# Latent attention: normalisation on GpSimd, ScalarE's copies before its exponentials, projections in every second step

## The chip, the cores and the metric

One core of a Trainium2 chip. The metric is the device time of one execution in microseconds (us); less is better.

## What is computed

Two transformer layers on 4 x 256 tokens of width 256. Only the first layer's attention (latent attention, 16 heads) is touched by the change:

```python
q_a = hidden_states @ q_a_w.T
q = rmsnorm(q_a, q_a_ln_w) @ q_b_w.T            # 16 heads, 128 plain + 64 rotary columns each
q_nope, q_pe = (q[..., :NOPE], q[..., NOPE:])
ckv_full = hidden_states @ kv_a_w.T             # 64 latent + 64 rotary columns
kv = rmsnorm(ckv, kv_a_ln_w) @ kv_b_w.T
k_nope, v = (kv[..., :NOPE], kv[..., NOPE:])
q_pe = q_pe * cos + rotate_half(q_pe) * sin
scores = jnp.einsum('bhqd,bhkd->bhqk', query, key_s) * SCALE      # causal
probs = jax.nn.softmax(scores.astype(jnp.float32), axis=-1)
attn = jnp.einsum('bhqk,bhkd->bhqd', probs, v)
return attn @ o_w.T
```

After it come a mixture of experts with a shared expert, then a second attention and a ternary feed-forward. Products are made to nearly full precision from a rounded high part and a low part (what the rounding left) of each operand, three matmuls for one (`three`, L184 to L186). So nearly every result is copied twice: ScalarE writes the high part, VectorE or GpSimd the low part.

## The kernel before

`latent_attention` (L489) has one hand-written program for each engine. The heads are taken in 8 pairs; a **unit** is one head on one of the 4 batches, so there are 64 units, 8 in a pair. Every engine runs the same loop over steps, `for step in STEPS` (L666, L746, L833), GpSimd one over pairs (L862), and in a step it works for units of different age. Semaphores alone tie the engines together, and each engine takes its instructions in order.

What a unit u passes through: `scores` (TensorE, 6 matmuls into `s_ps`), `mask` (VectorE, `sm` and the row minimum `least`, L685 and L688), `exp` (ScalarE, two activations in place in `sm`, L772 and L774, with the row sums), `invert` (VectorE, reciprocal `rs`, L695), `norm` (ScalarE, two activations to `pn`, L781 and L782), `turn` (TensorE, 3 transposes into `t_ps`, L636), `probs_hi` and `probs_lo` (ScalarE `pth` L788, VectorE `ptl` L712), `context` (TensorE, 4 matmuls into `c_ps`, L647), `context_hi` and `context_lo` (ScalarE `cxh` L793, VectorE `cxl` L707), `output` (TensorE, 6 matmuls into `o_ps`), and once in two units `add_out` (VectorE, into `XR`, L702).

Beside the units each pair needs **auxiliary work**. Two folds of weights (`x_ps` from `pk`, L598 and L603; then high and low parts: `wqh`/`wql` L809 and L739, `wvh`/`wvl` L814 and L743). The rotary weights are split too (`rotary_hi` L800, `rotary_lo` L857). And four **projections** of queries ("pieces", 5 matmuls of 512 columns each). A piece is multiplied with sine and cosine on VectorE (`st` L726, `qt` L728), half of it is moved to other partitions by two DMAs of SyncE (`bt` from `st`, L568), added on GpSimd (L873), and split (`qh` ScalarE L823, `ql` GpSimd L876). `LEAD = 7` puts this work 7 steps ahead of the units that use it. `aux(step + LEAD)` runs the folds at places 0 and 1 of 8 and pieces at places 2, 3, 5 and 6. `Routing.part` (VectorE) computes the experts' rows in ten small parts during the first steps, GpSimd scatters the rows (L891), splits half an expert's weights in each of pairs 3 to 6 (L884), and SyncE loads experts' weights (`load_w1`), the last `SPARE = 2` of them after the last `ql`.

The orders in one step, which the change touches (u is the unit, n = step + 7):

```text
TensorE  scores(u=step), output(step-4), turn(step-2), context(step-3), aux(n)
VectorE  mask(step-1), fold or scale(n-1), add_out (odd steps), invert(step-1), probs_lo(step-2), context_lo(step-3), routing
ScalarE  norm(step-2), rotary, fold(n-1), queries_hi(n-3), exp(step-1), probs_hi(step-2), context_hi(step-3)
```

Of the kernel before, what the change touches and what calls it, by code (L numbers as in the profile page):

```python
# [21 lines left out]
P = 128  # L22
# [462 lines left out]
SPARE = 2  # L485
# [3 lines left out]
def latent_attention(L):  # L489
# [4 lines left out]
    with ExitStack() as ctx:  # L494
        pk, pk_landed = L.pk, L.pk_landed

# [3 lines left out]
        qt = [L.within(f"qt{i}", [P, CH], F32, spare + 16 * P + CH * i) for i in range(2)]  # L500

        st = [L.within(f"st{i}", [P, CH], F32, spare + 16 * P + CH * (2 + i)) for i in range(2)]
        wvh = [L.sb(f"wvh{i}", [P, 2, D], F32R, ctx=ctx) for i in range(3)]
        wvl = [L.sb(f"wvl{i}", [P, 2, D], F32R, ctx=ctx) for i in range(3)]
        qh = [L.sb(f"qh{i}", [P, 2, T], F32R, ctx=ctx) for i in range(2)]
        ql = [L.sb(f"ql{i}", [P, 2, T], F32R, ctx=ctx) for i in range(2)]
        bt = [L.sb(f"bt{i}", [P, CH], ctx=ctx) for i in range(2)]
# [9 lines left out]
        rs = [L.sb(f"rs{i}", [P, 2], ctx=ctx) for i in range(2)]  # L517
# [16 lines left out]
        NAUX = AUX * PAIRS  # L534
# [17 lines left out]
        with nc.Block() as block:  # L552

            @block.sync
            def _(sp):
# [25 lines left out]
            def _(pe):  # L581
                def aux(n):
                    p, i = n // AUX, n % AUX
                    if i > 1 and i not in PIECE:
                        return
                    out = x_ps[n % 2]
                    if i in (2, 3):
                        pe.wait_ge(w_lo, 2 * p + i - 1)
                    else:

                        wait(pe, scaled, 4 * p + {0: 0, 1: -1, 5: 2, 6: 1}[i])
                    w = pk
                    if i == 0:
                        pe.wait_ge(pk_landed, 16 * (p + 1))
                        for k in range(2):
                            for h in range(2):
                                c = K_NOPE + h * 2 * P + k * P
                                mm = nc.tensor.matmul(out[:, (2 * k + h) * CKV:(2 * k + h + 1) * CKV], w[:, c:c + P],  # L598
                                                      w[:, K_KB + h * CKV:K_KB + (h + 1) * CKV],
                                                      start=True, stop=True, skip_group_check=True)  # L600
                    elif i == 1:
                        for h in range(2):
                            mm = nc.tensor.matmul(out[:, h * D:(h + 1) * D], w[:, K_VB + h * P:K_VB + (h + 1) * P],  # L603
                                                  w[:, K_OW + h * D:K_OW + (h + 1) * D],
                                                  start=True, stop=True, skip_group_check=True)
                    else:
                        c, j = PIECE[i]
                        if i == 2:
                            pe.wait_ge(w_lo, 2 * p + 1)
                            pe.wait_ge(pe_lo, p + 1)  # L610
                        x, m = slice(c * CH, (c + 1) * CH), slice(j * P, (j + 1) * P)
                        wh, wl = wqh[p % 2], wql[p % 2]
                        three(nc, out[:], wh[:, 0, m], wl[:, 0, m], L.q0h[:, x], L.q0l[:, x], True, False)
                        nc.tensor.matmul(out[:], wh[:, 1, m], L.q1s[:, x], start=False, stop=False,
                                         skip_group_check=True)
                        mm = nc.tensor.matmul(out[:], wl[:, 1, m], L.q1s[:, x], start=False, stop=True,
                                              skip_group_check=True)
                    mm.then_inc(aux_done, 1)
# [34 lines left out]
                def output(u):  # L653
# [6 lines left out]
                    for r in range(2):  # L660
                        q = slice(r * P, (r + 1) * P)
                        mm = three(nc, o_ps[:, r, :], cxh[u % 2][:, q], cxl[u % 2][:, q],
                                   wvh[p % 3][:, h, :], wvl[p % 3][:, h, :], h == 0 and r == 0, h == 1 and r == 1)
                    mm.then_inc(out_done, 1)

                for step in STEPS:  # L666
                    if 0 <= step < U:
                        scores(step)
                    if 0 <= step - 4 < U:
                        output(step - 4)  # L670
                    if 0 <= step - 2 < U:
                        turn(step - 2)
                    if 0 <= step - 3 < U:
                        context(step - 3)
                    if 0 <= step + LEAD < NAUX:
                        aux(step + LEAD)

            @block.vector
            def _(dve):
# [34 lines left out]
                def aux_scale(n):  # L714

                    p, i = n // AUX, n % AUX
                    if i not in PIECE:
                        return
                    c, j = PIECE[i]
                    dve.wait_ge(aux_done, 6 * p + {2: 3, 3: 4, 5: 5, 6: 6}[i])  # L720
                    a, b, rows = 4 * p + 2 * c + j, 2 * p + c, rope_rows(j)
                    src = x_ps[n % 2][:].rearrange("p (b s) -> p b s", b=2)
# [4 lines left out]
                    wait(dve, q_lo, a - 1)  # L727
                    nc.vector.tensor_mul(qt[a % 2][:].rearrange("p (b s) -> p b s", b=2), src, tab).then_inc(scaled, 1)  # L728

                def aux_fold_lo(n):  # L730
                    p, i = n // AUX, n % AUX
                    if i >= 2:
                        return
                    dve.wait_ge(w_hi, 2 * p + i + 1)
                    if i == 0:
                        src = x_ps[n % 2][:, 0:4 * CKV].rearrange("p (k h c) -> p k h c", k=2, h=2)
                        hi = wqh[p % 2][:, :, 0:4 * CKV].rearrange("p k (j c) -> p k j c", c=CKV)[:, :, 0:4:3, :]
                        lo = wql[p % 2][:, :, 0:4 * CKV].rearrange("p k (j c) -> p k j c", c=CKV)[:, :, 0:4:3, :]
                        nc.vector.tensor_sub(lo, src, hi).then_inc(w_lo, 1)  # L739
                    else:  # L740
                        src = x_ps[n % 2][:].rearrange("p (h d) -> p h d", h=2)
                        wait(dve, out_done, 8 * (p - 2))
# [3 lines left out]
                for step in STEPS:  # L746
# [9 lines left out]
                    if 0 <= step - 2 < U:  # L756
                        probs_lo(step - 2)
# [1492 lines left out]
```

## Time and profile before

| | us |
|---|---|
| median of 3 runs | 692.32 (690.33 to 695.11) |
| the profiled execution: its time | 691.36 |
| its span, first to last instruction | 689.6 |
| latent attention: from the first scores to the last output | 54.4 to 283.6 |
| TensorE, VectorE, ScalarE, GpSimd busy, share of the whole span | 85%, 72%, 65%, 52% |

Times of rows are counted from the span's start. A busy TensorE is not one at its peak, because the ends of its matmuls are modelled and overlap the next ones; the distance from start to start says more. A number in brackets behind a row is the idle time of that engine just before it, with what ended it.

### The profile page before, as it was taken

The numbers are of one execution on the slowest core, as the hardware profiler recorded it, in microseconds if no ns is written. First come the engines' busy times: TensorE is split into PE (matmuls) and PEld (weight loads), VectorE is DVE, ScalarE is ACT, GpSimd is POOL, SyncE is SP. The second block draws the span as 40 slices with busy tenths as digits, with TensorE's granted clock in tenths as the row PEclk, the third lists the DMA queues.
The fourth block names the chain that finished last, engine by engine and source line by source line (L and its number), as shares of the span: only waits on it lengthen the run. The fifth ranks groups of instructions, "written<-read, shape, count | busy, mean of one in ns | idle before, by whom it ended". The sixth has DMA issues, their size and how long they took to land. (4 is left out here: it accounts for less than half of the span.)

```text
span 689.6 us, 13182 instructions
## 1 busy us (share of the span) xinstructions
PE 583.2 (85%) x3766; PEld 517.7 (75%) x3766; DVE 497.3 (72%) x1549; ACT 446.5 (65%) x1240; POOL 360.7 (52%) x309
## 2 busy tenths in 40 slices
PE   3676799999999997489979897889948998889896
PEld 3655688888888887368868776678845897789886
DVE  5665878778768776487546544998755655899996
ACT  2625688787888888495545553633233863899995
POOL 0305245464655552044657756555347786775753
PEclk9868999999999999799999999999989999999999
DMA  9133223322342013145754773110108990034000
GB/s 296 69 137 126 66 93 89 135 77 93 102 129 89 28 28 146 53 147 168 237 192 156 278 253 108 39 30 24 32 1 272 121 154 19 1 47 63 17 17 17
DMA packets 45878, 71.56 MB, mean 104 GB/s; under 512 B 4336, under 2 KB 34928, under 8 KB 45296
## 3 DMA queue, kind: packets, MB, share of 16 engines
q1 hardware_dynamic: 44272, 66.53, 33.7%
q0 software_dynamic: 1536, 4.20, 1.9%
q8 instruction: 32, 0.52, 0.3%
q14 instruction: 38, 0.31, 0.2%
HBM read 51.04 MB, written 15.47 MB: 96 GB/s over the span
## 5 line engine op out<-in xcount | busy, mean ns | idle before, releaser
L1295 POOL TENSOR_TENSOR rw2l<-raw,rw2h 128x1024 fp32r<-128x1024 f32 x23 | 57.0, 2478 | 80.4 <-ACT rw2h L1214 80.4
L1856 POOL TENSOR_TENSOR pn<-ex,rs 128x384 f32<-128x384 f32 x64 | 52.8, 827 | 37.9 <-DVE rs L1791 37.8
L873 POOL TENSOR_TENSOR qt<-qt,bt 64x512 f32<-64x512 f32 x32 | 41.3, 1290 | 53.0 <-DMA bt<-st 51.6
L876 POOL TENSOR_TENSOR ql<-qt,qh 128x512 fp32r<-128x512 f32 x32 | 41.1, 1286 | 48.3 <-ACT qh L823 48.3
L184 PE MATMUL o_ps<-wvh,cxh 128*128 128x256 f32 x128 | 40.6, 318 | 21.0 <-DVE cxl L707 20.8
L1214 ACT CAST rw2h<-raw 128x1024 fp32r<-128x1024 f32 x23 | 24.2, 1050 | 36.6 <-PE rd_ps L186 24.7
L184 PEld LDWEIGHTS o_ps<-wvh,cxh 128*128 128x128 f32 x128 | 24.2, 189 | 29.6 <-DVE cxl L707 29.6
L712 DVE TENSOR_TENSOR ptl<-t_ps,pth 128x384 fp32r<-128x384 f32 x64 | 35.6, 557 | 11.7 <-ACT pth L788 9.8
L1741 ACT ACTIVATE ex<-sm,nm 128x256 f32<-128x256 f32 x64 | 33.0, 516 | 11.2 <-DVE nm L1786 10.8
L1679 PE MATMUL t_ps<-ident,pn 128*128 128x128 f32 x192 | 32.8, 280 | 8.9 <-DVE ptl L1796 8.0
L772 ACT ACTIVATE sm<-sm,least 128x128 f32<-128x128 f32 x64 | 25.7, 401 | 20.8 <-DVE least L688 20.4
L1796 DVE TENSOR_TENSOR ptl<-t_ps,pth 128x384 fp32r<-128x384 f32 x64 | 35.5, 555 | 1.4 <-ACT pth L1750 1.1
L186 PE MATMUL o_ps<-wvh,cxl 128*128 128x256 f32 x128 | 36.5, 285 | 0.0
L185 PE MATMUL o_ps<-wvl,cxh 128*128 128x256 f32 x128 | 36.3, 284 | 0.0
L184 PE MATMUL rd_ps<-rw2h,ath 128*128 128x256 f32 x92 | 26.7, 290 | 10.9 <-DVE y L1267 9.5
L1693 PE MATMUL c_ps<-pth,vz 128*128 128x256 f32 (+1 forms) x128 | 34.6, 292 | 0.0
L695 DVE RECIPROCAL rs<-sums 128x2 f32<-128x2 f32 x64 | 10.1, 158 | 33.3 <-ACT sm L774 33.3
L1404 ACT ACTIVATE sg<-g_ps 128x512 f32<-128x512 f32 x16 | 9.6, 598 | 37.6 <-PE g_ps L186 37.5
L788 ACT CAST pth<-t_ps 128x384 fp32r<-128x384 f32 x64 | 29.6, 462 | 6.6 <-PE t_ps L636 6.6
L636 PE MATMUL t_ps<-ident,pn 128*128 128x128 f32 x192 | 32.4, 278 | 1.3 <-ACT pn L782 1.2
L1750 ACT CAST pth<-t_ps 128x384 fp32r<-128x384 f32 x64 | 30.8, 481 | 3.3 <-PE t_ps L1679 1.2
L782 ACT ACTIVATE pn<-sm,rs 128x256 f32<-128x256 f32 x64 | 31.9, 498 | 0.0
(334 smaller groups left out, 2491.6 us busy)
## 6 DMA issues: line engine op xcount, KB each, us to landing
raw<-in_w SPq DMA_DIRECT2D x23, 512.0 KB, 3.8
raw<-in_w SPq DMA_DIRECT2D x8, 1024.0 KB, 5.1
pk<-in_pairs SPq DMA_DIRECT2D x8, 832.0 KB, 4.7
bt<-st SPq DMA_DIRECT2D x64, 64.0 KB, 2.0
qs<-heads SPq DMA_DIRECT2D x6, 512.0 KB, 16.7
kz<-heads SPq DMA_DIRECT2D x24, 128.0 KB, 11.3
expert_rows<-zero SPq DMA_DIRECT2D x1, 2944.0 KB, 15.4
xg<-expert_rows SPq DMA_DIRECT2D x23, 128.0 KB, 2.9
```

The costliest lines, as they stand in the source:

```text
L184: nc.tensor.matmul(out, wh, xh, start=start, stop=False, skip_group_check=True)
L185: nc.tensor.matmul(out, wh, xl, start=False, stop=False, skip_group_check=True)
L186: return nc.tensor.matmul(out, wl, xh, start=False, stop=stop, skip_group_check=True)
L712: nc.vector.tensor_sub(ptl[u % 2][:], t_ps[u % 2][:, 0:3 * P], pth[u % 2][:]).then_inc(pt_lo, 1)
L873: nc.gpsimd.tensor_add(qt[a % 2][rows, :], qt[a % 2][rows, :], bt[b % 2][rows, :]).then_inc(q_added, 1)
L876: nc.gpsimd.tensor_sub(ql[p % 2][:, j, c * CH:(c + 1) * CH], qt[a % 2][:], qh[p % 2][:, j, c * CH:(c + 1) * CH]).then_inc(q_lo, 1)
L1295: nc.gpsimd.tensor_sub(w2l[i % 3][:], raw2[i % 3][:], w2h[i % 2][:]).then_inc(w2_lo, 1)
L1679: mm = nc.tensor.transpose(t_ps[u % 2][:, i * P:(i + 1) * P], pn[u % 3][:, part * P:(part + 1) * P], L.ident[:])
L1693: mm = nc.tensor.matmul(c_ps[g % 2][:, k * P:S], v, part[u % 3][:, k * S:S + k * P], start=(h % 4 == 0 and k == 0 and i == 0), stop=(h % 4 ...
L1741: nc.scalar.activation(ex[i][:, 0:S], sm[u % 2][:, 0:S], ACT.Exp, bias=nm[i][:, 0:1], accum_out=sums[i][:, 0:1])
L1796: nc.vector.tensor_sub(ptl[u % 3][:], t_ps[u % 2][:, 0:LIVE], pth[u % 3][:]).then_inc(pt_lo, 1)
L1856: nc.gpsimd.tensor_mul(pn[u % 3][:].rearrange("p (i c) -> p i c", c=P), ex[u % 4][:, 0:LIVE].rearrange("p (i c) -> p i c", c=P), rs[u % 4] ...
```

## The change

1. `norm` leaves ScalarE. GpSimd does it as one multiply of 128x384 (`rs` gets a third column, so `invert` becomes two reciprocals). GpSimd's program becomes a loop over steps like the others.
2. The units get one step more from scores to output: turn(step-3), context(step-4), output(step-5), and with them probs and context copies.
3. ScalarE takes the older units' copies first and the exponentials last; VectorE takes `probs_lo` and `context_lo` ahead of `invert`, and `add_out` moves to even steps.
4. Pieces are at places 0, 2, 4 and 6 of 8 (TensorE runs them in odd steps), the fold for the values at 1, that for the queries of the next pair at 5. `queries_hi` and `queries_lo` come 4 places behind, the add 3.
5. `qt` gets four buffers for two. `STEPS` begins three steps earlier; the ten routing parts now lie in the ten steps before unit 0. `SPARE = 3`: three experts' weights are loaded after the last `ql`.

The orders after it:

```text
TensorE  scores(step), output(step-5), turn(step-3), context(step-4), aux(n)      (piece when step is odd)
VectorE  mask(step-1), fold or scale(n-1), add_out (even), probs_lo(step-3), context_lo(step-4), invert(step-1), routing
ScalarE  probs_hi(step-3), context_hi(step-4), fold and rotary, queries_hi(n-4) (odd), exp(step-1), expert_hi
GpSimd   norm(step-2), add (n-3, even), queries_lo (n-4, odd), rotary_lo, expert half, scatters
```

```diff
-SPARE = 2
+SPARE = 3
-        qt = [... for i in range(2)]
+        qt = [... for i in range(4)]
-        rs = [L.sb(f"rs{i}", [P, 2], ctx=ctx) for i in range(2)]
+        rs = [L.sb(f"rs{i}", [P, 3], ctx=ctx) for i in range(2)]
-        PIECE = {2: (0, 0), 3: (0, 1), 5: (1, 0), 6: (1, 1)}
-        STEPS = range(-LEAD, U + 5)
+        HEAD = 3
+        PIECE = {0: (0, 0), 2: (0, 1), 4: (1, 0), 6: (1, 1)}
+        FOLD_V, FOLD_Q = 1, 5
+        STEPS = range(-LEAD - HEAD, U + 6)
...
# SyncE
-                        wait(sp, q_added, a - 3)
+                        wait(sp, q_added, a - 1)
-                        if a % 4 == 1 and p + 1 < PAIRS:
+                        if a % 4 == 0 and p + 1 < PAIRS:
...
# TensorE
-                    if 0 <= step - 4 < U:
-                        output(step - 4)
-                    if 0 <= step - 2 < U:
-                        turn(step - 2)
-                    if 0 <= step - 3 < U:
-                        context(step - 3)
+                    if 0 <= step - 5 < U:
+                        output(step - 5)
+                    if 0 <= step - 3 < U:
+                        turn(step - 3)
+                    if 0 <= step - 4 < U:
+                        context(step - 4)
...
# VectorE
-                    nc.vector.reciprocal(rs[u % 2][:], sums[u % 2][:]).then_inc(inverted, 1)
+                    nc.vector.reciprocal(rs[u % 2][:, 0:2], sums[u % 2][:])
+                    nc.vector.reciprocal(rs[u % 2][:, 2:3], sums[u % 2][:, 1:2]).then_inc(inverted, 1)
...
+                    if 0 <= step - 5 < U and step % 2 == 0:
+                        add_out((step - 5) // 2)
+                    if 0 <= step - 3 < U:
+                        probs_lo(step - 3)
+                    if 0 <= step - 4 < U:
+                        context_lo(step - 4)
                     if 0 <= step - 1 < U:
                         invert(step - 1)
-                    if 0 <= step - 2 < U:
-                        probs_lo(step - 2)
-                    if 0 <= step - 3 < U:
-                        context_lo(step - 3)
...
# ScalarE
-                    if 0 <= step - 2 < U:
-                        norm(step - 2)
...
+                    if 0 <= step - 3 < U:
+                        probs_hi(step - 3)
+                    if 0 <= step - 4 < U:
+                        context_hi(step - 4)
+                    if folded_q(n - 1) is not None:
+                        fold_q_hi(n - 1)
+                        if n > 0:
+                            rotary_hi(folded_q(n - 1))
+                    if folded_v(n - 1) is not None:
+                        fold_v_hi(n - 1)
+                    if piece(n - 4):
+                        queries_hi(n - 4)
                     if 0 <= step - 1 < U:
                         exp(step - 1)
-                    if 0 <= step - 2 < U:
-                        probs_hi(step - 2)
-                    if 0 <= step - 3 < U:
-                        context_hi(step - 3)
...
# GpSimd
+                def norm(u):
+                    pool.wait_ge(inverted, u + 1)
+                    wait(pool, turned, u - 1)
+                    nc.gpsimd.tensor_mul(pn[u % 2][:].rearrange("p (i c) -> p i c", c=P),
+                                         ex[u % 2][:].rearrange("p (i c) -> p i c", c=P),
+                                         rs[u % 2][:].unsqueeze(2).broadcast_to([P, 3, P])).then_inc(normed, 1)
```

## Rows read from the trace of the kernel before

**Rows 1.** Busy time by stretch: start:end, length, PE PEld DVE ACT POOL, clock, DMA share, GB/s.

```profile
87.58:250.65 163.07, 152.62 (x1105) 140.67 (x1104) 126.25 (x420) 135.73 (x429) 88.50 (x71) 1.00 0.28 89
250.65:283.60 32.95, 25.70 (x195) 23.28 (x193) 20.06 (x74) 23.60 (x78) 8.06 (x7) 1.00 0.24 84
```

**Rows 2.** TensorE in order of time: start, us, engine, line, operation, idle before.

```profile
179.78 0.39 PE L184 MATMUL o_ps<-wvh,cxh 128*128 128x256 f32 x1 [0.74 <-DVE cxl L707]
...
181.10 0.44 PE L647 MATMUL c_ps<-ptl,c 128*128 128x128 f32 x2
...
182.53 0.28 PE L184 MATMUL s_ps<-keh,qh 128*128 128x256 f32 x1
...
184.76 0.39 PE L184 MATMUL x_ps<-q0h,wqh 128*128 128x512 f32 x1
...
185.91 0.28 PE L184 MATMUL s_ps<-koh,qh 128*128 128x256 f32 x1
```

**Rows 3.** Waits between 100 and 250 us: who for whom, us, times, longest.

```profile
DVE rs L695 <- ACT sm L774: 22.2, 20, 1.9
```

**Rows 4.** ScalarE in order of time, of three steps.

```profile
90.97 0.61 ACT L823 CAST qh<-qt 128x512 fp32r<-128x512 f32 x1
...
179.67 0.57 ACT L814 CAST wvh<-x_ps 128x512 fp32r<-128x512 f32 x1
180.31 0.40 ACT L772 ACTIVATE sm<-sm,least 128x128 f32<-128x128 f32 x1
...
181.11 0.18 ACT L774 ACTIVATION_READ_ACCUMULATOR sm<-sm,least 128x1 f32 x1
...
181.59 0.37 ACT L793 CAST cxh<-c_ps 128x256 fp32r<-128x256 f32 x1
181.85 0.41 ACT L781 ACTIVATE pn<-sm,rs 128x128 f32<-128x128 f32 x1
182.16 0.50 ACT L782 ACTIVATE pn<-sm,rs 128x256 f32<-128x256 f32 x1
```

**Rows 5.** VectorE in order of time: a step with scale and add_out, the next one's beginning.

```profile
247.25 0.28 DVE L685 CUSTOM_DVE_ANT_0 sm<-s_ps,consts 128x128 f32<-128x128 f32 x1
...
249.23 0.68 DVE L702 TENSOR_TENSOR XR<-o_ps,XR 128x512 f32<-128x512 f32 x1
...
250.35 0.42 DVE L707 TENSOR_TENSOR cxl<-c_ps,cxh 128x256 fp32r<-128x256 f32 x1
250.68 0.28 DVE L685 CUSTOM_DVE_ANT_0 sm<-s_ps,consts 128x128 f32<-128x128 f32 x1
...
252.43 0.14 DVE L695 RECIPROCAL rs<-sums 128x2 f32<-128x2 f32 x1
```

**Rows 6.** Second attention, one line each: duration ns min/median/max, first and last start.

```profile
L1791 DVE RECIPROCAL rs<-sums x64: 136/142/148, 584.0 to 679.5; 128x1 f32<-128x1 f32 x64
...
L1856 POOL TENSOR_TENSOR pn<-ex,rs x64: 823/827/829, 584.2 to 679.7; 128x384 f32<-128x384 f32 x64
```

**Rows 7.** GpSimd in order of time.

```profile
77.64 1.31 POOL L876 TENSOR_TENSOR ql<-qt,qh 128x512 fp32r<-128x512 f32 x1 [1.32 <-ACT qh L823]
...
179.06 2.38 POOL L884 TENSOR_TENSOR w1l_all<-raw,w1h_all 128x1024 fp32r<-128x1024 f32 x1
181.72 0.98 POOL L891 DMA_INDIRECT expert_rows<-xn,rows  x1 [0.28 <-POOL w1l_all L884]
183.01 0.96 POOL L891 DMA_INDIRECT expert_rows<-xn,rows  x1 [0.30 <-issue]
```

**Rows 8.** The first pair: VectorE and ScalarE in order of time.

```profile
54.43 0.69 DVE L728 TENSOR_TENSOR qt<-x_ps,consts 128x512 f32<-128x512 f32 x1 [2.54 <-POOL ql L876]
...
77.58 0.23 DVE L473 TENSOR_TENSOR rt<-rt,before 128x64 f32<-128x64 f32 x1
77.72 1.31 DVE L474 TENSOR_TENSOR rt<-rt,before 128x64 f32<-128x64 f32 x1
...
80.92 0.40 ACT L772 ACTIVATE sm<-sm,least 128x128 f32<-128x128 f32 x1 [3.36 <-DVE least L688]
```

More of the change, by code:

```diff
@@ L581, in _, with fold_q @@
             def _(pe):
+                def fold_q(q, out):
+                    pe.wait_ge(pk_landed, 16 * (q + 1))
+                    wait(pe, scaled, 4 * (q - 1) + 2)
+                    for k in range(2):
+                        for h in range(2):
+                            c = K_NOPE + h * 2 * P + k * P
+                            mm = nc.tensor.matmul(out[:, (2 * k + h) * CKV:(2 * k + h + 1) * CKV], pk[:, c:c + P],
+                                                  pk[:, K_KB + h * CKV:K_KB + (h + 1) * CKV],
+                                                  start=True, stop=True, skip_group_check=True)
+                    mm.then_inc(aux_done, 1)
@@ L582, in aux @@
                 def aux(n):
-                    p, i = n // AUX, n % AUX
-                    if i > 1 and i not in PIECE:
+                    if n % AUX not in BANK:
                         return
[L586 to L617, printed above, removed]
@@ L618, in aux @@
-                    mm.then_inc(aux_done, 1)
+                    out = x_ps[BANK[n % AUX]]
+                    if folded_q(n) is not None:
+                        fold_q(folded_q(n), out)
+                    if folded_v(n) is not None:
+                        fold_v(folded_v(n), out)
+                    if piece(n):
+                        project(*piece(n), out)
                 def scores(u):
@@ L662, in output @@
                         mm = three(nc, o_ps[:, r, :], cxh[u % 2][:, q], cxl[u % 2][:, q],
-                                   wvh[p % 3][:, h, :], wvl[p % 3][:, h, :], h == 0 and r == 0, h == 1 and r == 1)
+                                   wvh[p % WV][:, h, :], wvl[p % WV][:, h, :], h == 0 and r == 0, h == 1 and r == 1)
                     mm.then_inc(out_done, 1)
@@ new lines, in fold_v_hi @@
+                def fold_v_hi(n):
+                    p = folded_v(n)
+                    act.wait_ge(aux_done, order(n))
+                    wait(act, out_done, 8 * (p - WV + 1))
+                    src = x_ps[1][:].rearrange("p (h d) -> p h d", h=2)
+                    nc.scalar.copy(wvh[p % WV][:], src).then_inc(w_hi, 1)
+                def queries_hi(n):
+                    p, c, j, a = piece(n)
+                    act.wait_ge(q_added, a + 1)
+                    wait(act, scored, 8 * (p - 1))
+                    nc.scalar.copy(qh[p % 2][:, j, c * CH:(c + 1) * CH], qt[a % 4][:]).then_inc(q_hi, 1)
@@ new lines, in _ @@
+                issued = 0
+                rotary_lo(0)
+                for step in STEPS:
+                    n, p = step + LEAD, step // 8
+                    if 0 <= step - 2 < U:
+                        norm(step - 2)
+                        pool.wait_ge(normed, step - 1)
+                    if piece(n - 3):
+                        rotate(n - 3)
+                    if piece(n - 4):
+                        queries_lo(n - 4)
+                    if folded_q(n - 2) is not None and n > 0:
+                        rotary_lo(folded_q(n - 2))
+                    if step % 8 == 5 and 3 <= p < 3 + 2 * EARLY:
+                        early((p - 3) // 2, (p - 3) % 2)
+                    if step % 8 == 4 and 0 <= p < PAIRS:
+                        if p == 1:
+                            pool.wait_ge(L.xs_clear, 16)
+                            pool.wait_ge(L.routing.routed, 1)
+                        for i in range(scatters(p), scatters(p + 1)):
+                            nc.gpsimd.indirect_dma_start(
+                                L.xs, bass.IndirectOffsetOnAxis(ap=L.rows[:, i // NT, i % NT:i % NT + 1], axis=0),
+                                L.xn[:, i % NT, :], None).then_inc(L.scattered, 16)
+                        issued = scatters(p + 1)
```

202 lines of the change are left out of this document (99 added, 103 removed).

## The prediction

> **What bounds the kernel now.** I read the page's busy shares first, then busy time by stretch, then the waits, and last the engines' instructions in order of time, because only these show what a step waits for. The change lies in latent attention alone. From the scores of unit 8 to those of unit 56, six pairs, it takes 163.07 us, 27.2 us a pair, 6.8 us for two steps; TensorE counts as busy for 152.62 us of it at full clock, ScalarE for 135.73, VectorE for 126.25, GpSimd for 88.50 [rows 1]. The reader should see that three engines are nearly full, so that none alone sets the pace.
>
> The order of time shows the pace. A step without auxiliary work needs 2.23 us of TensorE (182.53 to 184.76), a piece 1.15 us more (184.76 to 185.91) [rows 2]. So a pair of 8 steps with 4 pieces needs 8 x 2.23 + 4 x 1.15 = 22.4 us, and with the two folds, which I bound by nothing and by a piece each, 22.4 to 24.7 us. The measured 27.2 us are 2.5 to 4.8 us above that. The rest is waiting in front of `output`, as in the row with 0.74 us behind `cxl` [rows 2]. What makes `cxl` late is VectorE standing in `invert` for the exponentials: 22.2 us of waiting in 20 cases between 100 and 250 us [rows 3]. That the exponentials are late has to do with what ScalarE does ahead of them.
>
> **The change, part by part.**
>
> *Norm to GpSimd.* ScalarE loses two activations of 0.41 and 0.50 us a unit [rows 4]. GpSimd gains 0.83 us a unit, priced by the same multiply in the second attention [rows 6]; VectorE gains one reciprocal of 0.14 us [rows 6]. The normalised unit is turned two steps later, so GpSimd's time is off the path as long as GpSimd isn't late.
>
> *GpSimd's load.* Per pair: 8 norms (6.6 us), 8 instructions of a piece like `ql` at 1.3 us (10.5 us), two or three scatters 1.29 us apart, and in pairs 3 to 6 one expert half of 2.38 us [rows 7]; the rotary split is at most one more of 1.3 us. That is 21 to 25 us, under any pair time that I find below. But scatters and expert half fall in two successive steps, 8p+4 and 8p+5: 2.6 or 3.9 us and then 2.4 us on top of 2.1 us a step. With a norm due about every 3.6 us GpSimd gets 2 to 3 us behind and has about 2.5 us of slack. I take 1 us in all for it (0 to 8 us).
>
> *The new order, which decides.* I follow the queues from the end of `context` in an odd step s.
> 1. ScalarE is held by `cxh(s-4)` until that context is done. Then come `queries_hi`, as every odd step has a piece there, and only then exp(s-1). `cxh` takes 0.26 us to the next start, `qh` 0.61 us, the two activations with the last sum read 0.98 us (180.31 to 181.29) [rows 4]: 1.85 us.
> 2. VectorE has `invert(s-1)` as its last instruction of step s, so it stands there until then. Everything of step s+1 is queued behind it, and this is an even step, with mask, the piece's two multiplications, add_out, `ptl` and at last `cxl(s-3)`. Before, the same instructions with one reciprocal among them took 247.25 to 250.77, 3.52 us; the other parity of piece has 1.75 us instead of 1.98 for mask and multiplications [rows 5], so 3.29 to 3.52 us, and 0.14 us for the second reciprocal.
> 3. TensorE needs `cxl(s-3)` for the output of step s+2, and from this output to the end of the context in that step it takes 1.76 us (179.78 to 181.54) [rows 2].
>
> Three or four handovers at 0.04 us (the gap that I read between an end and the start that it released, an estimate) add 0.15 us. So two steps take 1.85 + 3.4 + 0.14 + 1.76 + 0.15 = 7.3 us; as `qh` and the second reciprocal are counted whole, while their successors start a little before they end (as `cxh`'s does, 0.26 against 0.37 us), I take 7.15 us, with 7.0 and 7.4 us as ends. Before it was 6.8 us. TensorE, which needs 2 x 2.23 + 1.15 = 5.6 us for the two steps, stands some 1.5 us before each odd step's output. Relief of ScalarE doesn't shorten this chain: norm isn't on it, the pieces' copy and the exponentials are, one behind the other, and VectorE's heaviest step comes wholly after them.
>
> *Folds.* They too sit between `cxh` and exp in odd steps. The one for values adds 0.57 us, or 0.47 from start to start [rows 4]; that for the queries with `rotary_hi` is two copies of 128x256 like `cxh`, 0.26 us each. So about 0.5 us a fold, 11 of them between units 8 and 56.
>
> *Sum for units 8 to 56.* 24 times two steps at 7.15 is 171.6 us, the folds add 5.5: 177.1 against 163.07, that is +14 us (+10.5 at 7.0, +20 at 7.4).
>
> *The first pair.* Here something is won. `qt` with two buffers made VectorE wait 2.54 us for the low part of an older piece, and a routing part made exp wait 3.36 us for its mask [rows 8]; both go, since there are four buffers and the parts now run while VectorE waits for the first pieces. On the other side TensorE now runs the next pair's first fold ahead of unit 0 and must await that pair's weights, which sets unit 0 back; no row prices this, so I bound it by nothing and by 6 us (both gains lost), and take the middle. That gives 2.54 + 3.36 - 3 = 3 us won at unit 8; I take -3.5 us, as the routing parts had more such waits than the one shown (-6 to +1).
>
> *The end.* After unit 56 there are no pieces but for two late copies, and the same chain without them costs 7.15 - 0.6 - 1.3 = 5.3 us for two steps; that wins about 1 us, the additional step of the pipeline costs about 2.5. I take +1.5 us (0 to +3). The third expert load after the last `ql` is hidden by the rest of the attention: its DMA share is 0.24 of 33 us now [rows 1], and there is room for half as much again.
>
> *Shared port.* Two equal VectorE instructions with both operands in SBUF took 0.23 and 1.31 us [rows 8]; the long one ran beside a GpSimd instruction from 77.64 to 78.95 [rows 7]. So GpSimd's added work could stretch VectorE's: if it held up one instruction in each two steps by a norm's 0.83 us, 24 x 0.83 = 20 us more. The instructions of the loop have one operand in PSUM, though, and the reciprocals of the second attention never took over 0.148 us beside the same multiply [rows 6], so I add nothing. The Trainium skill (SBUF — State Buffer, Who interferes with whom) says that a VectorE instruction with two SBUF inputs contends with a GpSimd one that reads SBUF, and one with at most one such input doesn't. By that rule, the trace agrees, the sum stays.
>
> **Total.** 14 - 3.5 + 1.5 + 1 for GpSimd = +13 us, and 1 us for slips that the chain doesn't hold: 691.4 + 14 = 705.4 us against the profiled execution's 691.36. The median is 1 us higher, so I say 706 us.
>
> **The rivals.**
> - *TensorE becomes the bound, faster.* It would be so if the exponentials weren't tied to the context of the same step, or VectorE were early enough. For it speaks that ScalarE loses a quarter of its work and that units get a step more. Then a pair takes at most 24.7 us, six pairs 148, -15 us, with start and end -2: about 675 us; with `cxl` still late in steps without a piece, up to 683. It decides where two steps cost under 6.5 us, 0.65 less than I add up. Against it: every term is a measured duration in a strict queue. Chance 0.13.
> - *The chain costs what the old pace does, no change.* If overlaps take 0.3 us more off the two steps than I allow (6.85 us), the folds are half hidden, and the first pair gains 3.5 us: +1.2 +2.8 -3.5 +2.5 = +3, 692 to 698 us. Chance 0.11.
> - *GpSimd late.* If a burst isn't caught up within a pair, each of pairs 3 to 6 loses 2.5 us more: 716 us. It decides where GpSimd's lag after step 8p+5 exceeds the slack of 2.5 us. Chance 0.04. The shared port holding up VectorE, or the granted clock falling to its half because TensorE pauses 1.5 us in every 7, gives as much or more: 0.02 together; against the clock speaks that it stayed at 1.00 from 250.65 to 283.60 with TensorE busy 78% [rows 1].
> - *My forecast*, 701 to 712 us: 0.70.
>
> **How the numbers follow.** About 1% (6.9 us) is what a measurement of this kernel tells from no change. Slower by more holds the forecast and GpSimd's case: 0.76; within 1% 0.11; faster 0.13. The range leaves out the faster case and the far end of the last: 694 to 716 us.
>
> **What would show it.** Right: between units 8 and 56 two steps take 7.0 to 7.4 us; TensorE's `o_ps` waits for `cxl` over 1 us in odd steps and never in even ones; VectorE's reciprocal waits 0.5 us or more for the exponentials in odd steps; ScalarE's busy share falls and idle time appears in front of `cxh`; GpSimd's norm isn't what `t_ps` waits for. Wrong: if `o_ps` hardly waits and pairs take 25 us, the tie of exp to `cxh` is no bound; if `t_ps` waits for `pn`, GpSimd is; if VectorE's `ptl` and `cxl` grow beyond 0.6 us, the port is.

## The result, and the profile after

| | before | after |
|---|---|---|
| median, us | 692.12 (4 runs, 690.33 to 695.11) | 705.95 (4 runs, 700.62 to 708.44) |
| ratio | | 1.0181, 95% interval 1.0132 to 1.0230 |
| the profiled execution: time / span | 691.36 / 689.6 | 708.44 / 706.6 |
| busy share of TensorE, VectorE, ScalarE, GpSimd | 85, 72, 65, 52% | 83, 70, 57, 59% |
| scores of unit 8 at | 87.58 | 81.62 |
| units 8 to 56 (scores to scores) | 163.07 | 178.81 |
| scores of unit 56 to the start of the last output's last matmul | 32.7 | 36.3 |
| from there to the end of the span | 406.3 | 409.9 |

The kernel became 1.8% slower, 706 us as forecast. The stages of the attention give -6.0, +15.7 and +3.6, together +13.4 us, against +13.8 between the medians. The last row's +3.6 us is no part of it: but for the third expert load the code there is the same, the variants below, which have that load too, take 403 to 410 us there, and the profiled execution of after was the slowest of its four.

Busy time by stretch, after, in the columns of [rows 1]:

```profile
81.62:260.43 178.81, 153.58 (x1098) 140.28 (x1097) 126.54 (x470) 104.86 (x335) 128.09 (x119) 1.00 0.24 76
```

Six pairs contain the same work of TensorE and VectorE as in [rows 1] (153.6 and 126.5 us, before 152.6 and 126.3), and ScalarE got 31 us lighter, yet they take 15.7 us longer. TensorE is busy for 86% of the stretch and for 94% before: what was added is standing.

The waits between 100 and 250 us, after (who for whom, us, times, longest; before: [rows 3]):

```profile
ACT pth L810 <- PE t_ps L667: 61.2, 40, 3.0
...
PE o_ps L184 <- DVE cxl L738: 19.7, 25, 1.5
...
DVE rs L725 <- ACT sm L804: 11.1, 15, 0.9
...
DVE sm L715 <- POOL pn L885: 2.2, 4, 1.1
...
PEld t_ps L667 <- POOL pn L885: 0.3, 1, 0.3
```

ScalarE stands for 61 us in front of its first instruction of a step, `pth`, which waits for the turn (before it was 4.5 us in 12 cases). Its freed time became idle time at the head of its queue, ahead of everything else that it has to do in the step.

The chain of two steps, after, here put together in the order in which one releases the next. TensorE in order of time (columns of [rows 2]):

```profile
145.66 0.38 PE L184 MATMUL o_ps<-wvh,cxh 128*128 128x256 f32 x1 [1.35 <-DVE cxl L738]
...
146.98 0.44 PE L678 MATMUL c_ps<-ptl,c 128*128 128x128 f32 x2
147.26 0.40 PE L184 MATMUL x_ps<-q0h,wqh 128*128 128x512 f32 x1
...
149.13 0.28 PE L184 MATMUL o_ps<-wvh,cxh 128*128 128x256 f32 x1
...
152.91 0.39 PE L184 MATMUL o_ps<-wvh,cxh 128*128 128x256 f32 x1 [0.54 <-DVE cxl L738]
...
154.52 0.39 PE L184 MATMUL x_ps<-q0h,wqh 128*128 128x512 f32 x1
...
157.15 0.39 PE L184 MATMUL o_ps<-wvh,cxh 128*128 128x256 f32 x1 [0.61 <-DVE cxl L738]
```

ScalarE of the same stretch (as [rows 4]):

```profile
147.00 0.48 ACT L810 CAST pth<-t_ps 128x384 fp32r<-128x384 f32 x1 [2.11 <-PE t_ps L667]
147.46 0.37 ACT L815 CAST cxh<-c_ps 128x256 fp32r<-128x256 f32 x1
147.73 0.62 ACT L843 CAST qh<-qt 128x512 fp32r<-128x512 f32 x1
148.25 0.41 ACT L802 ACTIVATE sm<-sm,least 128x128 f32<-128x128 f32 x1
...
149.05 0.19 ACT L804 ACTIVATION_READ_ACCUMULATOR sm<-sm,least 128x1 f32 x1
```

And VectorE (as [rows 5]):

```profile
149.27 0.17 DVE L725 RECIPROCAL rs<-sums 128x2 f32<-128x2 f32 x1 [0.87 <-ACT sm L804]
...
149.41 0.27 DVE L715 CUSTOM_DVE_ANT_0 sm<-s_ps,consts 128x128 f32<-128x128 f32 x1
...
150.77 0.69 DVE L756 TENSOR_TENSOR qt<-x_ps,consts 128x512 f32<-128x512 f32 x1
151.38 0.68 DVE L733 TENSOR_TENSOR XR<-o_ps,XR 128x512 f32<-128x512 f32 x1
151.98 0.55 DVE L743 TENSOR_TENSOR ptl<-t_ps,pth 128x384 fp32r<-128x384 f32 x1
152.44 0.42 DVE L738 TENSOR_TENSOR cxl<-c_ps,cxh 128x256 fp32r<-128x256 f32 x1
...
155.61 0.69 DVE L769 TENSOR_TENSOR wvl<-x_ps,wvh 128x512 fp32r<-128x512 f32 x1 [2.08 <-ACT wvh L837]
```

One reads: context done (147.42), `cxh`, `qh`, the exponentials until 149.24, the reciprocals, the heavy even step until 152.86, and only then the output at 152.91; from there to the next piece 1.61 us. Piece to piece is 7.26 us. The output of the even step (149.13) waits for nothing.

The next odd step holds the fold for the values, and there a second tie shows. VectorE stands 2.08 us for ScalarE's `wvh` (155.61), with `ptl` and `cxl` queued behind it, and is at its reciprocals at 157.01, when the exponentials have just ended (156.98). The two ties end together there: the reciprocals don't wait, and the output of the even step at 157.15 waits 0.61 us.

### The profile page after: what moved, and what is told of

The parts are those of the page before. It is cut to its first block and busy times, and to the rows that moved or that the text cites. A ratio compares the mean times of both kernels' runs of the same rounds, so it can differ in the third digit from the quotient of the medians.

```text
span 706.6 us, 13192 instructions
## 1 busy us (share of the span) xinstructions
PE 589.1 (83%) x3766; PEld 519.9 (74%) x3766; DVE 494.1 (70%) x1613; ACT 404.4 (57%) x1112; POOL 415.3 (59%) x373
## 5 line engine op out<-in xcount | busy, mean ns | idle before, releaser
L885 POOL TENSOR_TENSOR pn<-sm,rs 128x384 f32<-128x384 f32 x64 | 52.9, 827 | 22.3 <-DVE rs L726 7.8
L1257 ACT CAST rw2h<-raw 128x1024 fp32r<-128x1024 f32 x23 | 24.1, 1048 | 35.0 <-PE rd_ps L186 30.8
L1722 PE MATMUL t_ps<-ident,pn 128*128 128x128 f32 x192 | 32.7, 280 | 8.7 <-DVE ptl L1839 8.0
L804 ACT ACTIVATE sm<-sm,least 128x256 f32<-128x256 f32 x64 | 31.9, 498 | 0.0
L1722 PEld LDWEIGHTS t_ps<-ident,pn 128*128 128x128 f32 x192 | 21.1, 142 | 14.1 <-issue 13.7
## 6 DMA issues: line engine op xcount, KB each, us to landing
expert_rows<-zero SPq DMA_DIRECT2D x1, 2944.0 KB, 15.7
```

Of the source, the lines that this page charges most:

```text
L885: nc.gpsimd.tensor_mul(pn[u % 2][:].rearrange("p (i c) -> p i c", c=P), ex[u % 2][:].rearrange("p (i c) -> p i c", c=P), rs[u % 2][:].unsq ...
L1722: mm = nc.tensor.transpose(t_ps[u % 2][:, i * P:(i + 1) * P], pn[u % 3][:, part * P:(part + 1) * P], L.ident[:])
```

## The experiments

All are edits of the kernel after. "Units 8 to 56" is read from each one's profiled execution, in which the kernel after has 178.81 us and before 163.07; ratios are to the kernel before. Unit 8 starts between 80.2 and 85.0 us in all of them but e7; with one profile each, what the edit and what chance makes of that isn't known.

The granted clock of TensorE over units 8 to 56 is 1.00 in both kernels and in e1, e3, e6, e7, e8 and e11. In e10 it is 0.99, in e4 and e12 0.98, in e2, e5 and e9 0.97, where it stood at half (1.2 for 2.4 GHz) for some us. So a part of these six variants' time is neither a wait nor work added: at most 0.03 of some 190 us, 5.7 us, an estimate from these clocks.

No run puts a part of the change into the kernel before. What each part costs there, and what set the pace there, is read from its trace only.

### Is it the chain? Copies put in (e5, e6)

```diff
+                    if step % 2 == 1 and 0 <= step < U:
+                        wait(act, spotted, step // 2)
+                        nc.scalar.copy(spot[:], CN[:, C_MASK:C_MASK + CH]).then_inc(spotted, 1)
                     if 0 <= step - 1 < U:
                         exp(step - 1)
```

The copy's tile and semaphore are left out here. The other one has `step % 2 == 0`: the same copy, as often, on the same engine.

> The changed kernel with one more copy of 128x512 on ScalarE right ahead of exp(step-1), in odd steps only (its output isn't used). It costs ScalarE about 0.55 us each. My theory (this place lies on the chain in odd steps, whatever ScalarE's idle time): it comes out one for one, 24 x 0.55 = +13 us for units 8 to 56, 716 to 722 us in all. Rival (ScalarE, busy 59% of that stretch, has room; the pace is set by VectorE's work or by GpSimd): no change, 704 to 708 us.

> The same additional copy, as many of them, but in even steps only. My theory: in even steps VectorE reaches its reciprocal 0.8 us after the exponentials have ended, so the copy is hidden: 0 to 2 us, 704 to 709 us. Rival (any additional work ahead of the exponentials costs its length): as much as in odd steps, 716 to 722 us.

Odd steps: 725.31 us, ratio 1.0458 [1.0387, 1.0529], units 8 to 56 193.94, +15.1 us. Even steps: 706.82 us, 1.0210 [1.0147, 1.0273], units 8 to 56 178.89, +0.1 us. ScalarE's load is no bound; its place in the odd step is.

The odd copies cost more than the range, and not all of it is the copy. Two successive pairs of e5 (columns of [rows 1]), and TensorE in order of time at the start of the slower one:

```profile
116.84:148.55 31.71, 25.94 (x186) 23.59 (x184) 20.96 (x79) 18.95 (x61) 19.58 (x19) 1.00 0.27 86
148.55:181.30 32.75, 27.50 (x186) 25.02 (x185) 21.06 (x79) 19.90 (x62) 21.96 (x20) 0.95 0.26 83
```

```profile
153.91 0.38 PE L184 MATMUL o_ps<-wvh,cxh 128*128 128x256 f32 x1 [1.55 <-DVE cxl L740]
...
156.52 0.63 PE L184 MATMUL x_ps<-q0h,wqh 128*128 128x512 f32 x1
```

At a granted clock of 1.00 the pair takes 31.7 us for 29.6: 2.1 us for four copies, and ScalarE shows 0.52 us from a copy's start to the next instruction's. That is one for one (the pair with three scatters hides a part: 32.1 us for 30.8). In three of the six pairs the clock fell to half for about 3.5 us, each time right behind a wait of 1.55 us for `cxl` (the first matmul of a piece shows 0.63 us for 0.39), and these pairs take 32.7 to 32.9 us, 1.0 to 1.2 us more. In the other three the same wait of 1.54 or 1.55 us was followed by no fall.

### Norm back on ScalarE (e3)

```diff
# ScalarE, first in the step
+                    if 0 <= step - 2 < U:
+                        norm(step - 2)
# GpSimd
-                    if 0 <= step - 2 < U:
-                        norm(step - 2)
-                        pool.wait_ge(normed, step - 1)
```

`norm` itself is again the two activations; its lines are left out.

> The changed kernel with its first part undone: the normalisation back on ScalarE as two activations, first in its step, all else as changed. My theory: norm isn't on the chain, ScalarE has idle time in front of its pth copy, so 704 to 710 us. Rival (GpSimd's norm is late, or its load stretches VectorE): faster than 702 us. Rival (ScalarE's relief is what held the loss down, its load counts): slower by 0.8 us a unit off the even steps at least, over 715 us.

707.00 us, 1.0173 [1.0124, 1.0222], units 8 to 56 177.96. Five of the six pairs take 29.6 us, as in the kernel after, so in this order norm is off the chain on either engine. The pair with three scatters takes 30.0 us instead of 30.8: most of what GpSimd's burst costs goes when GpSimd has no norm to do.

### Exponentials first (e1)

```diff
# ScalarE
+                    if 0 <= step - 1 < U:
+                        exp(step - 1)
                     if 0 <= step - 3 < U:
                         probs_hi(step - 3)
...
-                    if 0 <= step - 1 < U:
-                        exp(step - 1)
```

> The changed kernel with one edit: ScalarE does exp(step-1) first in its step, ahead of the probabilities' and the context's copies. My theory (the exponentials are tied to the end of the context in the same step, and VectorE stands in its reciprocal for them): the chain is cut, and what is left is VectorE's own work in an even step (3.5 us) and a round of mask, exp, pth, ptl, cxl in an odd one (2.9 us): 6.4 us for two steps, units 8 to 56 in 154 to 160 us for 178.8, total 683 to 691 us; VectorE's reciprocal hardly waits. Rival (GpSimd's norm, or pieces in every second step and the heavy even steps of VectorE, set the pace whatever ScalarE's order): 702 to 709 us as before the edit.

703.08 us, 1.0143 [1.0092, 1.0194], units 8 to 56 171.53. The direction is the theory's, the size isn't: 7.3 us won in the stretch, where at least 19 were expected, and VectorE's reciprocals no longer wait for the exponentials. The total, 2.9 us less, lies in the range of the rival (702 to 709 us). A pair without a burst takes 27.7 us for 29.6. Two rows of VectorE in order of time show what the tie had hidden:

```profile
164.26 0.29 DVE L715 CUSTOM_DVE_ANT_0 sm<-s_ps,consts 128x128 f32<-128x128 f32 x1 [1.17 <-POOL pn L885]
...
166.87 0.42 DVE L763 TENSOR_TENSOR wql<-x_ps,wqh 128x256 fp32r<-128x256 f32 x1 [1.96 <-ACT wqh L830]
```

In a fold's step VectorE stands 2 us for ScalarE's high part, with `ptl` and `cxl` queued behind it. And the mask waits for GpSimd's norm of the unit two before, because both use the same of two `sm` buffers.

### Invert one step later (e2), three `sm` (e9)

```diff
# VectorE
                         add_out((step - 5) // 2)
+                    if 0 <= step - 2 < U:
+                        invert(step - 2)
...
-                    if 0 <= step - 1 < U:
-                        invert(step - 1)
```

> The changed kernel with one edit on VectorE instead: the reciprocals of a unit are made one step later, after add_out (invert(step-2) for invert(step-1) at the step's end); ScalarE keeps its order. My theory: exponentials still end 1.85 us after the context, but nothing of VectorE's next step stands behind them any more, so two steps cost cxh, cxl and the even step of VectorE, 6.2 us: units 8 to 56 in 150 to 158 us with the folds, total 680 to 690 us. Rival (the norm on GpSimd, which now starts still later, is what matters): slower than 706 us. Rival (ScalarE's late exponentials hold up the units themselves, not VectorE): about 706 us.

720.54 us, 1.0363 [1.0311, 1.0415], units 8 to 56 194.58: a clear miss, of the wrong sign. The waits of this kernel between 110 and 260 us:

```profile
DVE sm L715 <- POOL pn L885: 24.5, 37, 3.6
```

The reciprocal came later by a step, so did norm, and mask(u) needs the buffer of unit u-2 back from norm. I had followed the wait that I took away and not who reads the buffer. With a third buffer:

```diff
-        sm = [L.sb(f"sm{i}", [P, 3 * P], ctx=ctx) for i in range(2)]
+        sm = [L.sb(f"sm{i}", [P, 3 * P], ctx=ctx) for i in range(3)]
-        nm = [L.sb(f"least{i}", [P, 2], ctx=ctx) for i in range(2)]
+        nm = [L.sb(f"least{i}", [P, 2], ctx=ctx) for i in range(3)]
...
# VectorE, mask
-                    wait(dve, normed, u - 1)
+                    wait(dve, normed, u - 2)
...
# ScalarE, exp
-                    wait(act, normed, u - 1)
```

> The run with late reciprocals once more (720.5 us, where I expected 680 to 690), now with three buffers for the scores' tile sm and its minimum for two. There mask waited for GpSimd's norm, 24.5 us in 37 cases between 110 and 260 us, since mask(u) reuses the tile of unit u-2. Theory A (my chain was right, and the late reciprocal only made norm late for this reuse): mask's wait goes, a pair falls to what exp first gave or better, 693 to 703 us. Rival B (GpSimd is simply too slow for the order, or turn waits for it): 715 us or more, with t_ps waiting for pn.

710.10 us, 1.0239 [1.0180, 1.0299], units 8 to 56 187.29. The mask's wait is gone and 7.3 us with it, but that lies between the two expectations. The waits between 110 and 260 us name the next in the queue, the folds, in five instructions each:

```profile
DVE wql L763 <- ACT wqh L829: 17.4, 5, 5.0
...
DVE wvl L769 <- ACT wvh L836: 12.4, 5, 2.5
```

### VectorE's part of the folds behind `cxl` (e4, e8)

```diff
# VectorE
-                    if folded_q(n) is not None:
-                        fold_q_lo(folded_q(n))
-                    if folded_v(n) is not None:
-                        fold_v_lo(folded_v(n))
...
                         context_lo(step - 4)
+                    if folded_q(n) is not None:
+                        fold_q_lo(folded_q(n))
+                    if folded_v(n) is not None:
+                        fold_v_lo(folded_v(n))
```

e4 has this on top of e2, e8 on top of e1. In e4 the reciprocals stand ahead of the folds' low parts, in e8 behind them.

> The edit of the late reciprocals, and besides VectorE's low parts of the two folds moved behind cxl in their step. My theory: in the 11 or so fold steps VectorE no longer stands for ScalarE's fold copy ahead of ptl and cxl (about 1.5 us each with the chain gone): 8 to 16 us less than with the late reciprocals alone, total 672 to 682 us, which would be faster than both kernels. Rival (folds are hidden): as with the late reciprocals alone within 3 us.

> The changed kernel with exp first on ScalarE, and VectorE's low parts of the folds moved behind cxl. The look at the run with exp first alone: two steps take 6.24 us where there is no fold, and 7.3 where VectorE stands 2 us for ScalarE's high part of a fold, ahead of ptl and cxl. Theory A (two ties held the kernel, exponentials and folds): with both gone a pair takes 25 to 26 us, units 8 to 56 152 to 158 us for 171.5, total 683 to 690 us, faster than the kernel before. Rival B (GpSimd's bursts or the heavy even steps alone hold it at what exp first reached): 700 to 705 us.

e4: 701.24 us, 1.0138 [1.0068, 1.0208], units 8 to 56 179.12. That is 15.5 us less than e2 in the stretch, the upper end of what was expected of this step. The total missed by 19 us, because it built on e2's. The mask's wait stayed (25.3 us in 31 cases), and that is the smaller part of it: with it gone (e10 below) the stretch takes 4.9 us less, the whole 1 us less by the medians. e8: 696.60 us, 1.0061 [1.0032, 1.0089], units 8 to 56 168.17, 3.4 us less than e1; the total is 6.6 us over the range. Its first pairs take 27.3 us, those with scatters and an expert half up to 29.6. GpSimd there, in order of time, and VectorE behind it:

```profile
157.07 0.96 POOL L933 DMA_INDIRECT expert_rows<-xn,rows  x1 [0.31 <-issue]
158.10 0.83 POOL L885 TENSOR_TENSOR pn<-sm,rs 128x384 f32<-128x384 f32 x1
...
160.38 2.38 POOL L909 TENSOR_TENSOR w1l_all<-raw,w1h_all 128x1024 fp32r<-128x1024 f32 x1
162.83 0.83 POOL L885 TENSOR_TENSOR pn<-sm,rs 128x384 f32<-128x384 f32 x1
```

```profile
163.81 0.29 DVE L715 CUSTOM_DVE_ANT_0 sm<-s_ps,consts 128x128 f32<-128x128 f32 x1 [1.14 <-POOL pn L885]
```

At 6.8 us for two steps, folds included, GpSimd's burst is no longer covered, though at 7.4 it nearly was.

### All of it, with either place of the exponentials (e11, e10)

e11 is e8 with three `sm`, e10 is e4 with three `sm`.

> Exp first, the folds' low parts behind cxl, and three buffers for sm and its minimum. With the first two alone (696.6 us, where I expected 683 to 690) VectorE's mask still waits for GpSimd's norm behind scatters and an expert half (sm is reused after two units), and pairs with an expert half take 28.6 to 29.6 us for 27.3. Theory A (GpSimd's bursts act through that reuse): the late pairs fall to 27 us or less and the wait of mask for pn is gone, units 8 to 56 152 to 162 us for 168.2, total 683 to 691 us. Rival B (turn waits for the late norm anyhow, or VectorE's even steps are the limit): 694 to 699 us.

> ScalarE in the changed kernel's order, exponentials last; the reciprocals one step later, folds' low parts behind cxl, three buffers for sm and its minimum. Theory A (what the exponentials at the end cost is only that VectorE stands for them; with this cut they may stay last): as good as exp first with the same folds and buffers, 683 to 692 us. Rival B (the reciprocal a step later makes norm, and so turn, late): t_ps waits for pn, 698 us or more.

e11: 691.06 us (10 runs), 0.9971 [0.9945, 0.9997], units 8 to 56 163.31, each just over its range (691 and 162 us). The mask's wait for norm is gone, and the pairs without an expert half take 26.4 us; the four with one take 27.3 to 28.5, not 27 or less, so GpSimd's bursts act in other ways too. e10: 700.09 us, 1.0121 [1.0079, 1.0163], 174.20; TensorE's turn now waits for norm (8.9 us in 8 cases), which was the rival. The two differ by 10.9 us in the stretch, but in two things at once, the place of the exponentials and that of the reciprocals, and no run tells them apart. e11 is the best version, and it is the kernel before's time over again.

What e11's pace is: ScalarE in order of time,

```profile
151.94 0.40 ACT L801 ACTIVATE sm<-sm,least 128x128 f32<-128x128 f32 x1 [1.63 <-DVE least L718]
...
154.92 0.40 ACT L801 ACTIVATE sm<-sm,least 128x128 f32<-128x128 f32 x1 [0.84 <-DVE least L718]
...
156.01 0.48 ACT L809 CAST pth<-t_ps 128x384 fp32r<-128x384 f32 x1
...
158.42 0.40 ACT L801 ACTIVATE sm<-sm,least 128x128 f32<-128x128 f32 x1 [1.58 <-DVE least L718]
```

and VectorE,

```profile
153.33 0.56 DVE L743 TENSOR_TENSOR ptl<-t_ps,pth 128x384 fp32r<-128x384 f32 x1 [1.42 <-ACT pth L809]
153.80 0.42 DVE L738 TENSOR_TENSOR cxl<-c_ps,cxh 128x256 fp32r<-128x256 f32 x1
```

In the odd step the exponentials wait for the mask, `pth` stands behind the exponentials, `ptl` waits for `pth`, and `cxl`, the reciprocals and the next mask stand behind `ptl`: 151.94 to 154.92, 2.98 us. In the even step VectorE works from one mask (154.26) to the next (157.76) without a wait, 3.5 us. Together that is 6.48 us for two steps, with no TensorE in it, and four times this and about 0.5 us for the folds make the 26.4 us. These are the two terms, 2.9 and 3.5 us, that I had expected to be left in e1. This ring (a chain that comes back to its beginning two steps later) I read from the trace only; no run takes it apart.

### GpSimd's expert half two steps later (e12)

```diff
-                    if step % 8 == 5 and 3 <= p < 3 + 2 * EARLY:
+                    if step % 8 == 7 and 3 <= p < 3 + 2 * EARLY:
```

On top of e11, to part the scatters from the half.

> Exp first, folds' low parts behind cxl, three buffers for sm, and GpSimd's half of an expert's weights moved from step 8p+5 to 8p+7, three steps behind the scatters. Before this edit (691.1 us) pairs 1 and 2, which have no expert half, take 26.4 us and pairs 3 to 6 take 27.3 to 28.5, with t_ps waiting 5.6 us for pn. Theory A (two bursts in successive steps are what GpSimd can't catch up): pairs 3 to 6 fall to 26.4 to 27 us, 3 to 5 us less, 686 to 688 us in all. Rival B (the half costs its time wherever it stands, as ScalarE's half does): 690 to 692 us.

695.01 us (12 runs), 1.0033 [1.0005, 1.0061], units 8 to 56 168.16: slower than e11 by 4 us, against both expectations. GpSimd and TensorE in order of time:

```profile
193.92 2.38 POOL L908 TENSOR_TENSOR w1l_all<-raw,w1h_all 128x1024 fp32r<-128x1024 f32 x1
...
198.64 0.73 POOL L877 TENSOR_TENSOR wql<-pk,wqh 128x256 fp32r<-128x256 f32 x1
```

```profile
197.27 0.55 PE L667 MATMUL t_ps<-ident,pn 128*128 128x128 f32 x3 [0.76 <-POOL pn L884]
...
199.43 0.75 PE L184 MATMUL x_ps<-q0h,wqh 128*128 128x512 f32 x1 [1.15 <-POOL wql L877]
```

The half now stands in front of the rotary low part, which the next pair's first piece needs at once. TensorE waits for norm and then for `wql`, and the step at this point takes 6.7 to 7.6 us where e11 has 4.2. Behind the two longer ones the granted clock fell to half (from 200 to 202 us it was 0.50), and pairs 5 and 6 have 0.94; so the 4 us are the waits and this fall together, and nothing here parts them.

### The routing parts back beside the units (e7)

```diff
-                    if 0 <= step + LEAD + HEAD < Routing.PARTS:
-                        L.routing.part(dve, step + LEAD + HEAD)
+                    if 0 <= step + LEAD - 4 < Routing.PARTS:
+                        L.routing.part(dve, step + LEAD - 4)
```

> The changed kernel with the ten routing parts back in steps -3 to 6, where they were. My theory: their place won time in the first pair (unit 8 starts at 81.6 us for 87.6 before); with them back unit 8 starts 2 to 5 us later, the rest is unchanged: 708 to 712 us. Rival (the four buffers of qt won it): 705 to 707 us.

712.04 us, 1.0249 [1.0196, 1.0302]; unit 8 starts at 89.02 for 81.62, units 8 to 56 178.31. Their early place is worth 6 us by the medians, 7.4 by unit 8, where I had expected 2 to 5. Not all of it is VectorE's time. TensorE waits 2.25 us for a mask there, and behind that its clock is at half:

```profile
81.61:88.40 6.79, 5.58 (x22) 5.09 (x23) 4.46 (x15) 2.23 (x9) 0.82 (x1) 0.51 0.09 22
```

0.49 of 6.79 us, up to 3.3 us of the 7.4, is the clock's, an estimate from this row. From unit 0 to unit 8 the mean granted clock is 0.86 here, 0.85 in the kernel before and 0.99 in the kernel after.

## Why the prediction was right, and where a term was off

- *What bounds it.* Right. No engine is full, TensorE stands for `cxl`, and only a strict order of instructions on three engines explains it. The odd and the even copy show it most directly: +2.1 us a pair at full clock for the one, nothing for the other. For the kernel before, the account of its pace is read from rows; no run tests it.
- *Two steps.* Forecast 7.15 us. Four intervals from piece to piece make up a regular pair: 7.26, 7.50, 7.26 and 7.59, 29.6 us in all. The first and third hold no copy of a fold. The others have the shorter parity of VectorE's mask and multiplications (1.74 us at 157.15 to 158.89, against 1.97 at 149.41 to 151.38), so without a fold they come to 7.03, and the mean of both parities is 7.15. That is a working from rows, as no interval of that parity is free of a fold.
- *Folds.* By the same working 0.47 and 0.56 us, forecast 0.5. Six pairs pay for 12 of them, not 11, as the first stands just ahead of unit 8: 6.2 us for 5.5. The size was right, the path only half: in a fold's step VectorE also stands about 2 us for ScalarE's high part (155.61), a wait that the forecast didn't have and that hid behind the exponentials.
- *Where the engines stand.* In part mis-told for TensorE. I had 1.5 us in front of every odd step's output, over 1 us each and none in even steps. In a pair the waits are 1.35, 0.54, 0.78 and 0.52 us in odd steps and 0.61 us in one even step. The 0.54 and 0.52 us are short because TensorE runs a fold in the step before; the 0.61 and 0.78 us follow VectorE's wait for a fold. VectorE's reciprocals wait for the exponentials as told in two of four odd steps (0.86 and 0.87 us), 0.48 us in the third and not at all in the step of `wvh`. ScalarE's idle time is in front of `pth` and not of `cxh`.
- *GpSimd.* Five of the six pairs take 29.6 us, the one with three scatters 30.8: 1.2 us for the forecast 1. Then 24 x 7.15 + 6.2 + 1.2 = 179.0, measured 178.81; forecast were 177.1 + 1 and 1 for slips. The twelfth fold and the burst thus came to 0.9 us more than their terms, as much as I had left for slips.
- *First pair.* Mis-sized: -3.5 us forecast, -6.0 measured. The setback by the next pair's weights came about as assumed (TensorE waits once, 3.3 us, for them, and unit 0 starts 4.5 us later; I had taken 3). It was the routing parts that I had priced by the one wait shown [rows 8], 3.36 us, with 0.5 us for the others; put back they cost 6 to 7 us. The term left at nothing is the granted clock: in the first pair it was 0.85 before and is 0.99 after, and in e7, with the parts back, 0.86. That four `qt` buffers won the 2.54 us is not tested by itself.
- *The end.* Mis-sized: +1.5 us forecast (0 to +3), +3.6 measured. I had 5.3 us for two steps without pieces, 1 us won over the stretch; they take 5.8. Before, most steps there took 2.86 us, so nothing was won, and the one more step of the pipeline costs 2.8. The chain there is another one, here at its place after unit 56 (all engines, in order of time):

```profile
270.52 0.39 PE L184 MATMUL o_ps<-wvh,cxh 128*128 128x256 f32 x1 [0.36 <-DVE cxl L738]
...
271.34 0.49 PE L667 MATMUL t_ps<-ident,pn 128*128 128x128 f32 x3
...
271.86 0.48 ACT L810 CAST pth<-t_ps 128x384 fp32r<-128x384 f32 x1 [1.31 <-PE t_ps L667]
...
272.37 0.56 DVE L743 TENSOR_TENSOR ptl<-t_ps,pth 128x384 fp32r<-128x384 f32 x1 [1.02 <-ACT pth L810]
...
272.85 0.41 DVE L738 TENSOR_TENSOR cxl<-c_ps,cxh 128x256 fp32r<-128x256 f32 x1
...
273.32 0.39 PE L184 MATMUL o_ps<-wvh,cxh 128*128 128x256 f32 x1 [0.32 <-DVE cxl L738]
```

  Output, turn, `pth`, `ptl`, `cxl`, output: 2.8 us here and 2.9 us on the mean, because `cxl` stands behind `ptl` and `ptl` waits for the turn of the same step. Taking the pieces out of the old chain left this one.
- *The two errors* are -2.5 and +2.1 us and cancel by luck; the total is closer than its terms.
- *The port and the clock.* `ptl` and `cxl` stayed at 0.55 and 0.42 us, and from unit 8 on the granted clock stayed at 1.00, with waits of TensorE up to 1.35 us and once 1.54 us: nothing added, as forecast. The clock's case was nearer than the price I gave it: in e5 waits of 1.55 us were followed by a fall in three of six pairs.
- *The faster rival.* It needed the tie of the exponentials gone. In e1, e8 and e11 it is gone, and e11's 163.3 us are still 15 above the 148 that I gave it. Where I misjudged was behind the first tie: I took TensorE to be next. In fact four stood close together: VectorE for the folds' high parts, the mask for norm through a buffer, GpSimd's bursts, and the ring of mask, exponentials, `pth`, `ptl` and VectorE's even step. My expectations for e1, e2, e4, e8, e9 and e12 missed for that reason, those for e5 and e7 in part by the clock, and e11 came out just over its range.

## What to carry to other kernels

When several in-order engines are each 60 to 90% busy, write the two or three rings that pass through their queues as sums of rows, and compare a reordering by them and not by what it takes off an engine; a copy put in at one place and then at another tells cheaply which ring it is. An operation that waits should not stand ahead of work that others wait for; moved later, it helps only if what it feeds isn't then late itself (e2, e10). When a wait is moved or taken away, follow next who reads the buffers that it guarded and what each later instruction of that queue feeds: in this kernel the second tie was within a microsecond of the first (two steps without a fold took 7.26 us, and 6.47 in e1). And compare stretches only beside their granted clock: a longer wait of TensorE can cost more than itself.

## What the runs showed of the hardware

- VectorE's small multiply of 128x2 in the second attention, with one operand, was held up by GpSimd. One line of the kernel after (duration in ns min/median/max), and one case with GpSimd's row ahead of it:

```profile
L1829 DVE TENSOR_SCALAR nm<-mx x64: 142/150/1049, 599.1 to 695.0; 128x2 f32<-128x2 f32 x64
```

```profile
608.20 1.28 POOL L1889 TENSOR_TENSOR xcf<-xcf,XTl 128x512 f32<-128x512 f32 x1
...
608.47 1.04 DVE L1829 TENSOR_SCALAR nm<-mx 128x2 f32<-128x2 f32 x1
```

  It ended at 609.51, just behind GpSimd's 609.48. The forecast had told of operands in pairs only, and of one SBUF input as safe. The Trainium skill (SBUF — State Buffer, Who interferes with whom) says the latter only outside the modes that use both ports, and counts `tensor_scalar` among the operations that can enter one and then contend with GpSimd; the trace agrees. The reciprocals beside it, of the same 128x2, took 152 to 166 ns and never did that: they are what the changed part of the kernel uses.
- Norm on GpSimd took 827 ns on the mean for 64 in the first attention and for 64 in the second, the same to the nanosecond, beside quite different work on VectorE.
